# A vision transformer layer: two first-stage loads, each split by partitions over two DMA queues

**Profile.** How to read it: one execution, slowest core, us unless ns; L and a number is a source line. 1 busy time by engine, 2 the same in 40 slices (tenths; PEclk the granted TensorE clock), 3 DMA queues, 4 the chain that set the end, 5 groups by cost and what they waited for, 6 DMA issues and landing times.

```text
span 78.6 us, 2493 instructions
## 1 busy us (share of the span) xinstructions
PE 73.0 (93%) x1017; PEld 63.5 (81%) x1017; DVE 47.4 (60%) x143; ACT 36.1 (46%) x83; POOL 14.1 (18%) x46
## 2 busy tenths in 40 slices
PE   4997999999999999999999999999999999999900
PEld 4996999898989999889877899879987789677500
DVE  4700198933888061897588558786294976997020
ACT  0002999700006806708931964267767554207500
POOL 2000007040006104000000000000032840853060
PEclk9999999999999999999999999999999999999985
DMA  1899999950021440114540002035354000000664
GB/s 16 290 415 310 296 327 324 328 153 0 9 104 21 46 40 6 48 65 43 49 113 4 8 0 95 14 35 56 36 50 44 0 0 0 0 8 4 151 142 129
DMA packets 17614, 7.42 MB, mean 94 GB/s; under 512 B 14194, under 2 KB 16740, under 8 KB 17604
## 3 DMA queue, kind: packets, MB, share of 16 engines
q1 hardware_dynamic: 16116, 4.86, 28.5%
q10 hardware_dynamic: 1408, 2.26, 9.1%
q0 software_dynamic: 80, 0.15, 0.9%
HBM read 5.62 MB, written 1.65 MB: 92 GB/s over the span
## 4 chain that ended last, share of the span: by engine, by line
PE 85%; DMA 7%; POOL 1%; ACT 1%; POOLq 1%; SPq 0%; issue 0%
PE ps L835 14%; PE ps L768 10%; PE ps L899 9%; PE ps L829 8%; PE ps L919 8%; DMA first<-first_in 7%; PE ps L870 6%; PE ps L883 5%; PE ps L914 5%; PE ps L757 5%; PE ps L749 4%; PE ps L955 4%; PE ps L818 2%; PE ps L965 1%; POOL out_patch L213 1%; PE ps L742 1%
## 5 line engine op out<-in xcount | busy, mean ns | idle before, releaser
L835 PE MATMUL ps<-hnT,wqk 96*128 96x256 f32 (+3 forms) x48 | 11.5, 383 | 0.0
L835 PEld LDWEIGHTS ps<-hnT,wqk 96*128 96x128 f32 (+1 forms) x48 | 8.8, 190 | 1.4 <-issue 0.3
L371 ACT ACTIVATE kdb<-ps,small 64x256 f32<-64x256 f32 x16 | 6.2, 466 | 7.8 <-PE ps L835 7.8
L768 PE MATMUL ps<-first,x_sb 128*128 128x192 f32 x48 | 8.3, 329 | 0.0
L292 POOL TENSOR_TENSOR rstd<-ve,mhalf 128x2 f32<-128x2 f32 (+1 forms) x4 | 3.0, 744 | 28.2 <-DVE ve L505 28.2
L768 PEld LDWEIGHTS ps<-first,x_sb 128*128 128x128 f32 x48 | 7.8, 197 | 0.1
L283 POOL TENSOR_TENSOR rstd<-ve,mhalf 128x2 f32<-128x2 f32 (+1 forms) x5 | 3.4, 681 | 23.8 <-DVE ve L505 23.8
L899 PE MATMUL ps<-vd,pT 102*32 102x102 f32 x256 | 7.3, 254 | 0.0
L919 PE MATMUL ps<-wox,oT 96*128 96x213 f32 (+1 forms) x32 | 6.8, 350 | 0.0
L398 ACT ACTIVATE oT<-ps 96x256 f32<-96x256 f32 x8 | 5.1, 639 | 3.6 <-PE ps L914 3.6
L393 ACT ACTIVATE pT<-ps 102x512 f32<-102x512 f32 x8 | 4.8, 598 | 4.1 <-PE ps L883 3.4
(11 more groups left out here) (118 smaller groups left out, 134.2 us busy)
## 6 DMA issues: line engine op xcount, KB each, us to landing
x_sb<-x_in ACTq DMA_DIRECT2D x1, 768.0 KB, 10.1
x_sb<-x_in SPq DMA_DIRECT2D x1, 768.0 KB, 12.2
v_scratch<-v_sb SPq DMA_DIRECT2D x4, 192.0 KB, 2.0
vd<-v_scratch SPq DMA_DIRECT2D x24, 32.0 KB, 2.8
out_patch<-fin SPq DMA_DIRECT2D x6, 96.0 KB, 2.3
first<-first_in SPq DMA_DIRECT2D x1, 448.0 KB, 5.4
first<-first_in ACTq DMA_DIRECT2D x1, 448.0 KB, 6.1
x_sb<-x_in SPq DMA_DIRECT2D x1, 384.0 KB, 7.5
```

The source lines that it names most:

```text
L371: sc.activation(patch_places(kdb[:, s, n]), by_image(qbB[64:P, 0:TOK]), ACT.Copy, scale=mask[0:64, n:n + 1])
L768: last = pe.matmul(embedB[s][:, t], patches[s][:, k, t:TOK:2], wtok[:, k], start=(k == 0), stop=(k == KC - 1))
L835: last = pe.matmul(dst[:, 0:n], wqk[0:C + c, c, col * P:(col + 1) * P], hnT[0:C + c, c, tokens(s):tokens(s) + n], start=(c == 0), stop=(c ...
```

**Starting point.**

| what | value |
|---|---|
| time, median of 3 runs | 81.2 us (80.95 to 81.38) |
| the profiled execution, its own time | 80.44 us |
| its span in the profile | 78.6 us |
| TensorE matmul busy | 73.0 us (93%) |
| ScalarE busy | 36.1 us (46%) |
| share of the chain that ended last: TensorE | 85% |
| share of that chain: DMA | 7% |
| load of chunks 4 and 5, ScalarE's queue, issue to landing | 6.1 us |

**Computes.**

```python
patches = _patchify(x)                          # (64, 16, 768)
h = jnp.einsum('bnd,de->bne', patches, W) + b + pos_emb[None]
h = jnp.concatenate([broadcast(cls_tok), h], axis=1)   # (64, 17, 192)
h = h + attention(_layernorm(h), w_qkv, b_qkv, w_out, b_out)   # 12 heads of 16
h = h + _fff_forward(_layernorm(h), weights_in, weights_out)   # 21 nodes, depth 11
```

**Patch.** Chunks 2 and 3 are no longer one load of 128 partitions by SyncE, nor chunks 4 and 5 one by ScalarE. Each pair becomes two loads of 64 partitions, the lower half issued by SyncE and the upper by ScalarE. TensorE waits for 32 counts in place of 16 before each pair. The order of all other loads stays.

```diff
-            def load_first(i):
+            def load_first(i, rows=slice(0, P)):
                 a, b = FIRST[i]
-                sp.dma_start(first[:, a:b], first_in[:, a:b]).then_inc(in_first[i], 16)
+                sp.dma_start(first[rows, a:b], first_in[rows, a:b]).then_inc(in_first[i], 16)
...
             load_first(0)
-            load_first(2)
+            load_first(2, slice(0, 64))
+            load_first(3, slice(0, 64))
             sp.dma_start(x_sb[:, 0, 0:3], x_in[0, :, 0:3]).then_inc(in_x[1], 16)
...
-            def load_first(i):
+            def load_first(i, rows=slice(0, P)):
                 a, b = FIRST[i]
-                sc.dma_start(first[:, a:b], first_in[:, a:b]).then_inc(in_first[i], 16)
+                sc.dma_start(first[rows, a:b], first_in[rows, a:b]).then_inc(in_first[i], 16)
...
             load_first(1)
-            load_first(3)
+            load_first(2, slice(64, P))
+            load_first(3, slice(64, P))
             sc.dma_start(pos[0:64], posb[0:P:2]).then_inc(in_pos, 16)
...
             def project_first():
                 for i, (a, b) in enumerate(FIRST):
-                    pe.wait_ge(in_first[i], 16)
+                    pe.wait_ge(in_first[i], 16 if i < 2 else 32)
```

**Estimate beforehand.** TensorE was taken as bound by chunk arrival, then by ScalarE's woT copy: 0.3 us won at the loads, but the copy 0.45 us later, so about 0.2 us lost in sum, giving 81.4 us, range 80.9 to 81.8 us.

**Effect.** Change in run time: +1.8%.

The kernel took 82.25 us (median of 4 runs, 81.82 to 82.76) against 81.08 us before (80.62 to 81.38). The two medians are 1.17 us, or 1.4%, apart; the ratio estimated from the runs is 1.018, with a 95% interval of 1.0136 to 1.0223, so the kernel became slower.

A forecast was written before the change was run, and what follows sets the result against it.

The forecast's parts named there:

- The first step that failed: First-stage loads: chunks 2 and 3 land near 6.0 us, SyncE's second-stage tokens still at about 9.13 us; 0.3 us won.
- The second step that failed: Before the third stage: ScalarE's added issue costs 0.45 us, its woT copy ends at 14.9 us; about 0.2 us lost.
- The strongest way to a slower end: On ScalarE: two 64-partition issues cost 0.2 us more each, woT copy ends near 15.3 us, kernel takes 81.8 us.
- the wait of 0.55 us for chunks 2 and 3: In the first stage: TensorE's wait that the change can remove, 0.55 us, of which 0.3 us is kept.

**Why the prediction was wrong.**

The prediction was 81.4 us, no change, in a range of 80.9 to 81.8 us; measured were 82.25 us. Two of its steps failed.

**The first step that failed** was that the loads would land as early as before or earlier: chunks 2 and 3 near 6.0 us, as they no longer shared the DMA engines with chunks 4 and 5, and SyncE's load of the second stage's tokens at 9.13 us, as the bytes ahead of it in the queue were the same. The bytes were the same, but the rate was not. While the half loads moved, between 4 and 6.5 us, the DMA engines carried 261 GB/s where they had carried 416. Chunks 2 and 3 let TensorE go on at 6.76 us, later than the 6.57 us of before, and the second stage's tokens landed at 10.12 us. TensorE began the second stage at 10.21 instead of 9.44 us and took 4.29 us for it instead of 4.01; with these 1.05 us the third stage started at 15.82 us instead of 14.78.

**The main cause of the measured outcome** is that each load wrote 64 adjoining partitions, so that the DMA engines moved 261 GB/s and not 416 and all that waits for the loads was late; ScalarE's delay, told below, was nearly as long and stood behind it. With the same 64 rows and sizes in even and odd partitions the rate was 375 GB/s and the ratio to the kernel before 1.0093 instead of 1.018. With the loads cut by chunk, so that each covers all 128 partitions, it was 398 GB/s and 1.0053. And with the whole first stage in two loads on each queue, as many issues as before the change, halves against even and odd partitions gave 243 against 404 GB/s and 83.16 against 81.20 us.

The Trainium skill has this in "SBUF — State Buffer", section "Door 1: The DMA port swizzle": partitions 0 to 63 reach 8 of the 16 ports by which DMA enters SBUF, and a load into them measured 196 GB/s against 328 for all 128, a ratio of 0.60. The trace agrees: here two such loads, one on each half, were in flight together and came to 261 against 416, a ratio of 0.63. The section "Can I just issue two DMAs to hit both halves?" of that page answers no, and the trace agrees with that too: both queues were at work between 4 and 6.5 us, one on each half, at those 261 GB/s. That section gives as reasons that the two loads share the 16 DMA engines and that the ports follow the partitions that a single load spans. The even and odd loads share the engines as well and moved 375 GB/s, each spanning nearly all partitions; so the measurement fits the second reason, and sharing the engines does not by itself slow a load to 261 GB/s here.

**The second step that failed** was the price of ScalarE's delay. The third stage's projection also waits for ScalarE's copy of woT, and the prediction had that copy end 0.45 us later, at 14.9 us, for one added issue. But the three issues took 1.91 us where two took 0.89, and the copy ended at 15.67 us, 1.22 us later. This was not what TensorE waited for: with ScalarE relieved of two small loads, so that it finished its clears earlier than before the change, the kernel still took 82.2 us. TensorE was late by itself. But it was late by nearly the same amount. With even and odd partitions TensorE came sooner and did wait 0.37 us for that copy, and the third stage started 0.14 us behind its end; by that, as an estimate, the copy alone would have let the third stage of the changed kernel start at 15.81 us, against the 15.82 us measured. By this estimate either delay was enough for the loss at the third stage, and taking away one of them gained little there: nothing with ScalarE relieved, 0.2 us (15.62 against 15.82) with even and odd partitions. The rest of what even and odd partitions gave back lies in short waits later, and what sets those off was not isolated. Cutting by chunk took away most of both, as ScalarE's three issues then took 1.37 us.

**The strongest way to a slower end** that was named was two dearer issues on ScalarE, 0.2 us more each, and 81.8 us. Its condition came true and more: the two issues took 0.57 and 0.87 us. It was not needed for the outcome, as the kernel with ScalarE relieved was as slow. Added issues by themselves did cost something: with the old loads and one small spare load added on each queue the kernel took 81.81 us, ratio 1.0132. TensorE waited there for ScalarE's later load of the second stage's tokens, which landed 0.5 us later than before, and then started the third stage 0.14 us behind the copy of woT, 0.6 us late in all. The cost of halves and that of issues do not add, since TensorE waits for the later of them. Why ScalarE's load landed later there, at 399 GB/s, was not isolated.

**What held** is that the wait of 0.55 us for chunks 2 and 3 could be removed by letting both queues carry them: cut by chunk, the matmuls ran on through chunk 3. But a wait of 0.47 us for chunks 4 and 5 took its place, and the second stage's tokens then set the pace, so the end came no sooner.

**What to carry to other kernels.**

If a load has to be split over two queues, split it along its free dimension, so that every part still covers all 128 partitions; a split into lower and upper halves lowered the rate here from 416 to 261 GB/s with both halves in flight at once. No split was faster than the whole loads, the best being 0.5% slower. Read the GB/s of a stretch and not the busy share of the DMA engines, which was 1.03 and 1.04 here at 416 and 261 GB/s. And where the loads behind are also waited for, moving one load forward is worth only the time until the next one lands, while each added issue delays everything that its engine does later. Where two delays end at nearly the same time, as the loads and ScalarE's copy did here, taking away one of them shows little of what it costs; a run without either is needed.

**What the runs showed of the hardware.**

An issue of a first-stage load of 64 partitions took longer than one of 128: behind the first of each queue, 0.57 to 0.87 us against 0.42 to 0.45 us, though it has half the rows. The even and odd loads took 0.57 to 0.68 us as well, so this goes with the number of rows and not with where they lie. It is not only the load itself: SyncE's next issue, the same load of 128 partitions in each kernel, took 0.58 us behind the halves and 0.43 us behind whole loads. What sets these times was not isolated. Why two half loads in flight together, one on each half, reach 261 GB/s and not the full rate is not shown by these runs; the packets of 3,584 bytes took 206 ns each on average in place of 140, and 151 ns in even and odd partitions. With the whole first stage in two loads on each queue, the packets of 5,376 bytes took 357 ns in halves and 244 ns in even and odd partitions.
